# Head 15's rotation in two pieces, gate rows one at a time, routing by token tile, and gates that begin with the high tokens

### What does this kernel compute?

```python
mod = (silu(c) @ wmod).reshape(B, 6, 1, -1)
sa, ca, ga, sb, cb, gb = (mod[:, n] for n in range(6))
ga = (2 * (ga >= 0) - 1) * max(abs(ga), 0.25)      # gb likewise
h = layernorm(x) * (1 + ca) + sa
x = x + ga * attention(h)        # rope on q and k, causal softmax, output projection
h = layernorm(x) * (1 + cb) + sb
probs = softmax(h @ router_w.T)                    # 32 experts
rw, sel = top_k(probs, 8); rw = rw / sum(rw)
for e in range(32):
    w_e = sum(where(sel == e, rw, 0))
    acc += ((silu(h @ w_gate[e]) * (h @ w_up[e])) @ w_down[e]) * w_e
x = x + gb * acc
```

### Which lines change?

- Head 15's rotation is done in two pieces. Piece 0 (the first 256 key columns and the 256 query columns, 512 of 768 by `rotation`) is added and split by VectorE and ScalarE, piece 1 (the other 256 key columns) by GpSimd and ScalarE; tile 0's scores of head 15 wait for piece 0 only.
- Head 14's scores are taken tile 1 first; head 15's probabilities of tile 0 are turned in the other bank.
- The gate rows are four separate products: row 0's two around the last scores and turns, row 1's two behind the last projection of head 14; row 1 is copied out by ScalarE instead of VectorE. One of the idle matmuls is dropped.
- The gate operations of row 0 on VectorE move behind the low part of head 13's output and the last row maximum. `add_kept` and `gated(1)` move ahead of the norm and of the low part of tile 0's tokens.
- Routing (shift, softmax, top 8, weights) is done for each tile by itself, tile 0 while tile 1 is being normed; `norm2(1)`, `shift_scale2(1)` and `h2_low(1)` are interleaved with it.
- Steps 0 and 2 take their gate matmuls with high tokens first, low tokens last. The turns of hidden values and the down projections follow the steps at a fixed distance of 2 and 3 steps from the start, where before step 0 was turned after step 3.

The diff, without its context lines and without the new tiles' and semaphores' declarations:

```diff
@@ -36,10 +36,6 @@
-TURNS = {s: [s - 2] for s in range(HELD + 1, STEPS + 2)}
-TURNS.update({HELD - 1: [0], HELD: [1, 2]})
-DOWNS = {s: [s - 3] for s in range(HELD + 2, STEPS + 3)}
-DOWNS.update({HELD: [0], HELD + 1: [1, 2]})
@@ -53,7 +49,7 @@
-WARM_FIRST, WARM_TURN, WARM_NORM = 24, 8, (1, 2, 0)
+WARM_FIRST, WARM_TURN, WARM_NORM = 24, 8, (0, 2, 0)
...
@@ -193,8 +192,8 @@
-        ex, shares, picked = [PS[:, BK_OUT[1], n * QT * E:(n + 1) * QT * E].rearrange("p (t e) -> p t e", e=E)
-                              for n in range(3)]
+        ex, shares, picked = zip((ex_first[:, :], shares_first[:, :], picked_first[:, :]),
+                                 [PS[:, BK_OUT[1], n * E:(n + 1) * E] for n in range(3)])
@@ -207,6 +206,10 @@
+        def turn_bank(m, t):
+            return BK_T[1] if m == H - 1 else BK_T[t]
...
@@ -341,6 +345,16 @@
+        def row_of(n):
+            return PS[:, (BK_ROWS, BK_T[1])[n], 0:M]
+        def rotation(ap, part):
+            if part == 0:
+                return ap.rearrange("p (k n) -> p k n", n=Q)[:, 0:3:2, :]
+            return ap[:, Q:T]
@@ -453,13 +467,12 @@
-            def modulation_rows():
-                for n in range(2):
-                    for c in range(C):
-                        last = nc.tensor.matmul(PS[:, BK_ROWS, n * M:(n + 1) * M], c_silu[:, c, :],
-                                                wrows_sb[:, c, n * M:(n + 1) * M], start=(c == 0), stop=(c == C - 1))
-                last.then_inc(rows_done, 1)
+            def modulation_row(n, c):
+                last = nc.tensor.matmul(row_of(n), c_silu[:, c, :],
+                                        wrows_sb[:, c, n * M:(n + 1) * M], start=(c == 0), stop=(c == C - 1))
+                if c == C - 1:
+                    last.then_inc(rows_done, 1)
@@ -514,18 +527,25 @@
-            def score(m):
+            def score_tile(m, t):
+                mine = slice(T + t * P, T + (t + 1) * P)
+                mm3(score_of(m, t), rot_hi[:, m % 2, mine], rot_lo[:, m % 2, mine],
+                    rot_hi[:, m % 2, 0:KEYS[t]], rot_lo[:, m % 2, 0:KEYS[t]], True, True).then_inc(scored, 1)
+            def score(m, which):
                 pe.wait_ge(rotlo_done, m + 1)
-                for t in tiles(m):
-                    if m < H - 1:
-                        reach(pe, exped, place(m - 1, t))
-                        if t == 0:
-                            reach(pe, aolo_done, min(m - 1, LATE))
-                    else:
-                        pe.wait_ge(exped, place(m - 1, 0))
-                    mine = slice(T + t * P, T + (t + 1) * P)
-                    mm3(score_of(m, t), rot_hi[:, m % 2, mine], rot_lo[:, m % 2, mine],
-                        rot_hi[:, m % 2, 0:KEYS[t]], rot_lo[:, m % 2, 0:KEYS[t]], True, True).then_inc(scored, 1)
+                for t in which:
+                    reach(pe, exped, place(m - 1, t))
+                    if t == 0:
+                        reach(pe, aolo_done, min(m - 1, LATE))
+                    score_tile(m, t)
+            def score_last(t):
+                pe.wait_ge(rotlo_done, H + t)
+                if t > 0:
+                    pe.wait_ge(exped, last_place(H - 2, 0))
+                score_tile(H - 1, t)
@@ -533,9 +553,14 @@
-                    reach(pe, pt_out, last_place(m - 1, t))
+                    if (m, t) == (H - 1, 0):
+                        pe.wait_ge(pt_out, place(H - 3, 1))
+                    elif (m, t) == (H - 2, 1):
+                        pe.wait_ge(pt_out, last_place(H - 1, 0))
+                    else:
+                        reach(pe, pt_out, last_place(m - 1, t))
-                        last = nc.tensor.transpose(PS[:, BK_T[t], k * P:(k + 1) * P],
+                        last = nc.tensor.transpose(PS[:, turn_bank(m, t), k * P:(k + 1) * P],
@@ -569,7 +594,7 @@
-                    pe.wait_ge(exped, place(H - 1, t))
+                    pe.wait_ge(exped, last_place(H - 1, t))
@@ -604,7 +629,7 @@
-                score(j)
+                score(j, tiles(j))
@@ -620,16 +645,18 @@
             turn_prob(H - 3, tiles(H - 3))
-            score(H - 2)
+            score(H - 2, [1, 0])
+            pe.wait_ge(roped, H)
             pe.wait_ge(silu_c, 2)
-            pe.wait_ge(roped, H)
-            modulation_rows()
-            score(H - 1)
+            modulation_row(0, 0)
+            score_last(0)
             attend_v(H - 3)
+            score_last(1)
             turn_prob(H - 2, [0])
+            modulation_row(0, 1)
+            turn_prob(H - 1, [0])
             project_o(H - 4)
-            turn_prob(H - 1, [0])
@@ -641,10 +668,13 @@
             project_last(H - 2, 1)
+            for c in range(C):
+                modulation_row(1, c)
                 pe.wait_ge(normed2, t + 1)
+                reach(pe, shifted, t)
@@ -672,6 +702,23 @@
+            def gate_first(s):
+                g, t = ORDER[s]
+                tok = slice(t * P, (t + 1) * P)
+                dst = PS[:, BK_GATE[s % 2], 0:GI]
+                pe.wait_ge(wlo_gu, C * (g + 1))
+                reach(pe, sil_done, s - 1)
+                pe.wait_ge(h2hi_done, t + 1)
+                for c in range(C):
+                    nc.tensor.matmul(dst, h2_hi[:, c, tok], gu_hi[g % ERING][:, c, 0, :], start=(c == 0), stop=False)
+                    nc.tensor.matmul(dst, h2_hi[:, c, tok], gu_lo[g % ERING][:, c, 0, :], start=False, stop=False)
+                pe.wait_ge(h2lo_done, t + 1)
+                for c in range(C):
+                    last = nc.tensor.matmul(dst, h2_lo[:, c, tok], gu_hi[g % ERING][:, c, 0, :],
+                                            start=False, stop=(c == C - 1))
+                last.then_inc(g_done, 1)
@@ -682,6 +729,8 @@
+                if s == 0:
+                    pe.wait_ge(shifted, QT)
@@ -694,23 +743,26 @@
             project_last(H - 1, 1)
-            keep_warm(WARM_NORM[1], BK_T[1])
+            keep_warm(WARM_NORM[1], BK_Q)
             route(0)
-            keep_warm(WARM_NORM[2], BK_T[1])
-            gate_up(0, 0)
+            keep_warm(WARM_NORM[2], BK_Q)
+            gate_first(0)
+            pe.wait_ge(row_kept, 1)
             gate_up(1, 1)
+            gate_first(2)
+            gate_up(2, 1)
             for s in range(2, STEPS + 3):
-                if s < STEPS:
+                if 2 < s < STEPS:
                     gate_up(s, 1)
-                for i in TURNS.get(s, []):
-                    turn_hv(i)
-                for i in DOWNS.get(s, []):
-                    down(i)
+                if s < STEPS + 2:
+                    turn_hv(s - 2)
+                if s > 2:
+                    down(s - 3)
@@ -755,6 +807,12 @@
+            def last_rot_high(part):
+                act.wait_ge(rotated, H + part)
+                reach(act, scored, 2 * (H - 2))
+                copy(rotation(rot_hi[:, (H - 1) % 2], part), rotation(rot_f[:, :], part)).then_inc(rothi_done, 1)
@@ -783,11 +841,11 @@
-                act.wait_ge(maxed, place(m, t))
+                act.wait_ge(maxed, last_place(m, t))
-                    act.wait_ge(rotated, H)
+                    act.wait_ge(rotated, H + 1)
...
@@ -868,6 +926,7 @@
+                    last_rot_high(0)
@@ -876,14 +935,14 @@
                 pt_copy(H - 3, t)
-            rot_high(H - 1)
+            last_rot_high(1)
             exp(H - 2, 0)
+            exp(H - 1, 0)
             exp(H - 2, 1)
-            exp(H - 1, 0)
             pt_copy(H - 2, 0)
+            pt_copy(H - 1, 0)
             exp(H - 1, 1)
-            pt_copy(H - 1, 0)
@@ -902,9 +961,10 @@
+            act.wait_ge(rows_done, 2)
+            copy(gate[:, 1, :], row_of(1)).then_inc(row_kept, 1)
-            tokens2(1)
@@ -916,22 +976,25 @@
-            for s in range(STEPS):
-                silu(s)
-                if s == 0:
-                    split_expert(*NORM_TURNS[1])
-                if s == 1:
-                    act.wait_ge(shifted, 1)
-                    nc.scalar.activation(ex, logit[:, :, :], ACT.Silu).then_inc(ex_done, 1)
-                for i in TURNS.get(s, []):
-                    hv_high(i)
-                if s >= 1:
+            def routing_silu(t):
+                act.wait_ge(shifted, t + 1)
+                nc.scalar.activation(ex[t], logit[:, t, :], ACT.Silu).then_inc(ex_done, 1)
+            routing_silu(0)
+            silu(0)
+            tokens2(1)
+            silu(1)
+            split_expert(*NORM_TURNS[1])
+            routing_silu(1)
+            for s in range(1, STEPS + 2):
+                if 1 < s < STEPS:
+                    silu(s)
+                if s > 1:
+                    hv_high(s - 2)
+                if s < STEPS:
-            for s in range(STEPS, STEPS + 2):
-                for i in TURNS[s]:
-                    hv_high(i)
@@ -1021,7 +1084,7 @@
-                dve.wait_ge(scored, place(m, t))
+                dve.wait_ge(scored, place(m, 1) if m == H - 2 else place(m, t))
@@ -1032,7 +1095,7 @@
-                dve.wait_ge(exped, place(m, t))
```

(135 more changed lines are left out.)

### What did one profiled run look like?

How to read it: one execution, slowest core, us unless ns; L and a number is a source line. 1 busy time by engine, 2 the same in 40 slices (tenths; PEclk the granted TensorE clock), 3 DMA queues, 4 the chain that set the end, 5 groups by cost and what they waited for, 6 DMA issues and landing times.

```text
span 197.3 us, 3662 instructions; the slowest of 8 cores (195.8 to 197.3 us)
## 1 busy us (share of the span) xinstructions
PE 190.2 (96%) x1195; PEld 168.6 (85%) x1195; DVE 133.5 (68%) x328; ACT 133.6 (68%) x293; POOL 130.2 (66%) x89
## 2 busy tenths in 40 slices
PE   7999999999999999999999999998999999999992
PEld 2348888899998998799999999986999999999992
DVE  2399998977677597577678779866595434425543
ACT  4085867998798999778779878646865566654230
POOL 0305278899799999996798972521599796693000
PEclk9999999999999999999999999999999999999999
DMA  5999942998102008009600110000066758110001
GB/s 99 306 291 335 337 172 55 256 322 213 62 7 99 3 1 213 6 0 218 208 3 0 30 51 3 0 3 0 2 159 221 204 137 239 45 40 0 3 0 53
DMA packets 6914, 21.70 MB, mean 110 GB/s; under 512 B 880, under 2 KB 1392, under 8 KB 6896
## 3 DMA queue, kind: packets, MB, share of 16 engines
q1 hardware_dynamic: 6896, 21.47, 37.3%
HBM read 21.20 MB, written 0.26 MB: 109 GB/s over the span
## 4 chain that ended last, share of the span: by engine, by line
PE 70%; POOL 12%; DVE 5%; issue 5%; ACT 3%; DMA 3%; SPq 0%; DVEq 0%; ACTq 0%; POOLq 0%
PE PS L447 19%; PE PS L449 17%; PE PS L448 17%; PE PS L552 7%; PE PS L538 4%; POOL rot_lo L1239 4%; DMA xn<-x 3%; PE PS L679 3%; POOL rot_f L1266 2%; POOL v_lo L1239 2%; POOL gu_lo L1239 2%; POOL qk_lo L1239 1%; ACT prob L791 1%; PE PS L460 1%; PE PS L487 1%
## 5 line engine op out<-in xcount | busy, mean ns | idle before, releaser
L1239 POOL TENSOR_TENSOR gu_lo<-raw_gu,gu_hi 128x768 fp32r<-128x768 f32 x16 | 29.3, 1849 | 7.3 <-ACT gu_hi L718 4.7
L1239 POOL TENSOR_TENSOR rot_lo<-rot_f,rot_hi 128x768 fp32r<-128x768 f32 x14 | 25.9, 1847 | 9.4 <-ACT rot_hi L718 9.3
L1205 DVE SCALAR_TENSOR_TENSOR hv<-PS,w_tok,sil 128x96 f32<-128x96 f32 x64 | 15.7, 310 | 21.3 <-PE PS L449 19.5
L1266 POOL TENSOR_TENSOR rot_f<-cosx,sinx 128x768 f32<-128x768 f32 x14 | 28.1, 2009 | 0.3 <-DVE sinx L1020 0.3
L1016 DVE TENSOR_TENSOR cosx<-PS,rope_sb 128x768 f32<-128x768 f32 x16 | 15.3, 958 | 16.5 <-PE PS L449 16.5
L791 ACT ACTIVATE prob<-PS,negmax 128x256 f32<-128x256 f32 (+1 forms) x31 | 17.7, 576 | 11.9 <-DVE negmax L1027 11.9
L1239 POOL TENSOR_TENSOR qk_lo<-raw_qk,qk_hi 128x512 fp32r<-128x512 f32 x15 | 19.6, 1306 | 6.6 <-DVE v_lo L1004 6.2
L447 PE MATMUL PS<-gu_hi,h_hi 128*128 128x384 f32 x64 | 22.0, 344 | 0.4 <-DVE h_lo L1152 0.4
L449 PE MATMUL PS<-gu_hi,h_lo 128*128 128x384 f32 x64 | 21.7, 339 | 0.0
L448 PE MATMUL PS<-gu_lo,h_hi 128*128 128x384 f32 x64 | 21.6, 338 | 0.0
L447 PE MATMUL PS<-h_hi,qk_hi 128*128 128x256 f32 (+1 forms) x62 | 21.1, 340 | 0.3 <-POOL qk_lo L1239 0.2
(11 more groups left out here) (143 smaller groups left out, 553.5 us busy)
## 6 DMA issues: line engine op xcount, KB each, us to landing
raw_gu<-wgu SPq DMA_DIRECT2D x8, 768.0 KB, 6.7
raw_qk<-wqk SPq DMA_DIRECT2D x7, 512.0 KB, 4.8
raw_d<-wd SPq DMA_DIRECT2D x8, 384.0 KB, 4.6
raw_v<-wv SPq DMA_DIRECT2D x4, 512.0 KB, 8.5
raw_o<-wo SPq DMA_DIRECT2D x4, 512.0 KB, 9.5
xn<-x SPq DMA_DIRECT2D x2, 256.0 KB, 4.2
wcols_sb<-wcols SPq DMA_DIRECT2D x2, 256.0 KB, 5.9
raw_qk<-wfirst SPq DMA_DIRECT2D x2, 256.0 KB, 8.0
```

Source lines behind the costliest of these rows:

```text
L1205: last = nc.vector.scalar_tensor_tensor(hv[:, s % HV, cols], up[:, cols], w_tok[:, t, g * GE + e:g * GE + e + 1], sil[:, s % SIL, cols], A ...
L1239: return nc.gpsimd.tensor_tensor(dst, src, hi.bitcast(F32), ALU.subtract)
L1266: nc.gpsimd.tensor_tensor(rot_f[:, :], cosx[:, :], sinx[:, :], ALU.add).then_inc(rotated, 1)
```

### How long did it take before?

| | |
|---|---|
| time, median of 3 runs | 199.08 us (199.07 to 199.51) |
| the profiled execution's own time | 199.12 us |
| its span on the slowest core (core 3) | 197.3 us |
| spans of the eight cores | 195.8 to 197.3 us |
| granted clock of the cores | 0.996 to 1.0 |
| TensorE busy | 190.2 us, 96% |
| VectorE / ScalarE / GpSimd busy | 68% / 68% / 66% |
| chain that ended last | TensorE 70%, GpSimd 12%, VectorE 5%, issue 5%, ScalarE 3%, DMA 3% |

### What happened to the run time?

The kernel needs nearly the same time, 0.33% less.

The changed kernel took 198.58 us (median of 21 executions), the kernel before 199.34 us (21, beside them). The ratio is 0.9967, 95% interval 0.9952 to 0.9981: faster by 0.66 us, between 0.38 and 0.96 us. Two executions of the changed kernel took 220 us, with a granted clock of 0.82 to 0.88 on four cores; they count in the medians but not in the ratio and the means.

What follows compares the result with a forecast made beforehand. TensorE was taken as busy nearly throughout, so time won before tile 1's turn should reach the end almost whole, with VectorE also setting the pace. 0.35 - 0.2 + 0.45 = 0.6 us gave 198.5 us, range 197.7 to 199.3.

Steps and rivals of the forecast that it cites:

- The gated residual starts 0.35 us sooner: Tile 0's residual behind the last projection: start near 129.85 instead of 130.20 us, with only 0.35 us of TensorE's relief counted.
- The forecast of 0.85 us: TensorE ahead of the gated residual: half of the eight gate-row matmuls (1.89 us for eight) leave its path, about 0.85 us.
- VectorE sets the pace too: Ahead of the gated residual: three gate operations directly before head 14's low part, so only 0.35 us of 0.85 counted.
- VectorE is relieved by a third of two 768-column passes: VectorE ahead of the gated residual: it loses the row copy and a third of two 768-column passes; no separate size.
- The moved row fills the wait before tile 0's turn and overruns it by 0.2 us: TensorE at 133.33 us: the moved matmuls fill the wait and run over it, a loss of about 0.2 us.
- Gating tile 1 early wins 0.45 us: Tile 1 gated before tile 0's low tokens: the 0.42 us operation at 135.22 leaves the path, about 0.45 us won.
- Gates that begin with high tokens add nothing: Gate matmuls before tile 1's turn: they start earlier but then wait for that same turn; nothing added.
- Routing by tile must merely be in time and wins nothing: First hidden values, wanted two gate-and-up halves earlier: tile 0's weights ready near 140 us, some 0.5 us to spare.
- The three terms of the forecast: Earlier residual 0.35 us, overrun of the moved matmuls -0.2 us, early gating of tile 1 0.45 us: sum 0.6 us.
- The feared late hidden values: Strongest way to lose: VectorE delivers hidden values late, TensorE stalls about 1 us around 142 to 147 us, giving 199.9 us.

### Why the total was forecast well and two of its steps were not

The main cause of the gain: part of the gate rows' matmuls no longer stands ahead of tile 0's first gating, and tile 1's gating left VectorE's path; of 1.22 us won in the span the first brought 0.48 us and the second 0.46 us, and 0.40 us came behind tile 1's turn. With all gate-row matmuls put back ahead of head 15's scores the kernel lost 1.28 us in its span (73.20 us for 71.92 us from head 14's scores to the last gating of the output) and was as slow as before (ratio 1.0013, 0.9974 to 1.0053); with tile 1's gating and the addition behind it put back it lost 0.4 us.

**The gated residual starts 0.35 us sooner, since TensorE is rid of 0.85 us and VectorE takes part of it back: right in mechanism, a little small.** It starts 0.48 us sooner. TensorE of the kernel before, core 3:

```profile
122.00 1.89 PE L460 MATMUL PS<-wrows_sb,c_silu 128*128 128x256 f32 x8
123.58 0.42 PE L447 MATMUL PS<-rot_hi 128*128 128x256 f32 x1
...
128.43 0.60 PE L538 MATMUL PS<-id_f,prob 128*128 128x128 f32 x4
128.79 0.37 PE L447 MATMUL PS<-o_hi,ao_hi 128*128 128x256 f32 x1
```

The eight gate-row matmuls took 1.58 us by the starts (the 1.89 us of the row holds a modelled end that overlaps). In the changed kernel four are left ahead of the gating, 0.31 us at 121.93 and 0.44 us at 124.82: 0.83 us less. The forecast of 0.85 us came near this although it was no half of 1.89 us either. Before, TensorE shows no wait between head 14's scores and the gating, and the chain that ended last runs over TensorE alone there: its own work set the time. In the changed kernel it stalls for head 14's low part, which VectorE does at 127.88 right behind the three gate operations, as forecast: four turns and the next matmul start 0.79 us apart (127.43 to 128.22) for 0.36 us before, so 0.43 us lost, of which the brackets show 0.19 us. 0.83 less 0.43 is 0.40 us; the other 0.08 us isn't explained.

What the forecast had only as "VectorE sets the pace too" is a chain that sets the time in the new order: in the changed kernel the chain that ended last runs over VectorE and ScalarE up to 128.22, and over TensorE from there to the gating. From head 15's first score to the gating it takes 7.41 us in the changed kernel, 7.44 us with the gate rows put back, 7.37 us with the rotation in one piece. In the kernel before the same stretch is 6.62 us, set by TensorE's work. With the gate rows ahead of head 15's scores, as before, but all else in the new order, the first gating comes 10.11 us behind head 14's scores, for 9.33 us in the kernel before: the rest of the new order by itself costs 0.78 us there and pays only because the rows moved. Which of its parts costs that, and what the moved rows would bring in the old order, no run shows.

**VectorE is relieved by a third of two 768-column passes: true, but the pieces do more.** The two passes took 0.69 us each for 0.95 and 0.96 us. They also let the scores start at once. With the rotation in one piece TensorE waited 0.42 us for the low part, and the first gating came 0.7 us later (9.56 us for 8.85 us behind head 14's scores).

**The moved row fills the wait before tile 0's turn and overruns it by 0.2 us: right.** It overran by 0.12 us, and the 0.36 us wait of the kernel before is gone.

**Gating tile 1 early wins 0.45 us: right.** The distance between the turns of the two norms fell from 4.86 to 4.40 us, and with tile 1's gating and addition put back it was 4.83 us.

**Gates that begin with high tokens add nothing: right.** With them undone the stretch from head 14's scores to the last gating of the output was 71.91 us, for 71.92 us.

**Routing by tile must merely be in time and wins nothing: in time it was, that it wins nothing failed.** The first hidden values ended at 141.52 us (140.53 and 0.99), 0.7 us ahead of their turn at 142.24, where 0.5 us was forecast. But the routing was taken as a risk with no gain, because TensorE seemed to run without gaps behind tile 1's turn. It did not. TensorE before, core 3, at the up matmuls of step 4:

```profile
146.47 0.34 PE L449 MATMUL PS<-gu_hi,h_lo 128*128 128x384 f32 x1
146.79 0.45 PE L447 MATMUL PS<-gu_hi,h_hi 128*128 128x384 f32 x1
147.08 0.34 PE L448 MATMUL PS<-gu_lo,h_hi 128*128 128x384 f32 x1
```

Starts 0.32 and 0.29 us apart instead of 0.175 us: 0.26 us lost, with no wait in brackets, since the modelled ends of the matmuls cover it. These up matmuls wait in the program for the hidden values of step 2, which ended at 146.74 us, just ahead. Routing by tile ends them earlier, and the stall is gone. Behind tile 1's turn 0.40 us were won; with routing of both tiles together and the old order of turns and down projections put back, the stall stood there again (0.26 us) and about 0.3 us came back. How much is the routing's and how much the order's is not shown, and the other 0.1 us isn't explained.

**Nothing outside the span was forecast: the second miss.** Routing by tile makes VectorE's work 336 instructions for 327 in the page's count, and the time outside the span 2.12 us for 1.78 us. With routing together and 14 idle instructions added it was 2.15 us. So routing by tile, with the order of turns that came with it, wins 0.3 us inside the span and pays 0.34 us outside it: about nothing in the device time, by these distances; the timed ratios (0.9967, and 0.9974 with routing together) are too wide to show so little.

The sum: 1.22 us won in the span less 0.34 us outside is 0.9 us, within the measured 0.38 to 0.96 us. The three terms of the forecast brought 0.48 - 0.12 + 0.46 = 0.82 us for 0.6 us. That the total still came close is in part luck: the missed gain of 0.40 us and the missed cost of 0.34 us nearly cancel. The feared late hidden values, with a stall of 1 us at 142 to 147 us, did not come: from head 14's scores to the end TensorE's only waits in brackets are the two of 0.19 and 0.47 us, and behind tile 1's turn the distances of the starts of its gate and up matmuls show no hidden one.

### What carries over to other kernels?

A busy engine may still be in the wrong order: work that no one needs soon should not stand ahead of the operation that starts the longest chain over other engines, even when it fills TensorE well. Put it where that chain makes TensorE wait; here four of eight matmuls behind head 14's last projection and two between turns did so, and putting all back cost 1.28 us. In a row of equal matmuls look at the distances of the starts and not at the idle time, as modelled ends hide stalls of 0.1 to 0.3 us (here 0.26 us with no wait shown, and 0.43 us shown as 0.19 us). And compare the device time less the slowest core's span before and after: a gain in the trace can be given back outside of it.

### What did the runs show of the hardware?

The time outside the span took two levels: 1.73 to 1.83 us with 327 or 328 counted VectorE instructions, 2.06 to 2.18 us with 336 or 341. Nothing between was run, so whether it is a step or a slope, and whether it lies ahead of the first instruction or behind the last, is open; that 336 and 341 differ by only about 0.03 us speaks for a step. The counts of the other engines don't part the two levels: the kernel with the rotation in one piece has no more instructions on TensorE, ScalarE and GpSimd (1194, 295, 89) than the one with routing together (1194, 295, 91), and stands at 2.12 us. The Trainium skill's page "Runtime: NRT & Kernel Launch", section "Instruction fetch mechanics", says that each engine's instructions are fetched in blocks of 256 and that the cost of crossing a block is mostly hidden. A block more of VectorE's stream would be one explanation of the 0.34 us, but no run here shows it: the profile counts the same instruction transfers in the kernels of either level, 10 of 0.16 MB together on one queue and 8 of 0.07 MB on another.

In 53 of the 132 executions of all kernels that count in ratios and means, one to three cores show a granted clock of 0.987 to 0.991, and their spans are 0.2 to 3 us longer than the median core's. With eight cores the slowest sets the time, so a change of 0.4 us needs the distances within one core; over 10 executions the device time did not resolve it.
